# The last 256 tokens of an attention block, worked in two halves

### What does this kernel compute?

```python
h = _layernorm(x) * (1 + ca) + sa                  # x: (2, 2048, 128)
for head in range(8):                              # 16 dimensions each
    q_h, v_h = relu(h @ enc_q[head]), relu(h @ enc_v[head])
    dist = jnp.sqrt((diff * diff * m_h).sum(axis=-1) + 1e-08)   # to 64 earlier tokens
    neg_d, loc = jax.lax.top_k(-dist, 32)
    infl = jnp.exp(dist_of_the_32)
    infl = infl / (infl.sum(axis=-1, keepdims=True) + 1e-08)
    context = jnp.einsum('btk,btkd->btd', infl, neighbor_v)
    heb_ctx = q_unit @ (hebb_U[head] @ hebb_V[head])
    out[head] = q_h * (context + gate * 0.1 * heb_ctx)
x = x + ga * (concat(out) @ decoder)
h = _layernorm(x) * (1 + cb) + sb
x = x + gb * (ffn(h) + bias)
```

### Which lines change?

The three turns behind the last block are gone. The last turn has an order of its own on every engine. GpSimd no longer weighs the last group: VectorE does it span by span, each right behind its last round. The last block's tokens are laid out so that its tile 0 holds the tokens of the first two groups of all streams and tile 1 those of the last two. Denominators, context, gate and decoder product are made for each half apart; the first half's are called ahead of the last group's transposes. For the last half the query is multiplied into the reciprocal and into the gate part. The residual of the last four tiles is added by VectorE from a product in token order, the moments of the second norm are taken there by `bn_stats` and `bn_aggr`, and VectorE writes the last four tiles. They are stored in three transfers.

```diff
+            def gate_product_half():
+                pool.wait_ge(heb_ready, SUPERS)
+                g.tensor_tensor(of_streams(QG[:]), half(G[:], 1), streams(Q, column(LAST) + HQ, HQ),
+                                ALU.mult).then_inc(qg_ready, 1)
+            def based(count, first, tiles):
+                pool.wait_ge(last_x1_ready, count)
+                g.tensor_tensor(X1R[:, first:first + tiles], X1[:, first:first + tiles],
+                                XTR[:, 2:3].to_broadcast([P, tiles, D]), ALU.add).then_inc(last_x1r_ready, 1)
+            def last():
+                n = NU * LAST
+                weigh(n - 1, 3)
+                distance(n, 0)
+                expand(n + 3)
+                weigh(n, 0)
+                distance(n + 1, 1)
+                gate(LAST - 1)
+                hebbian(LAST - 1)
+                refined(LAST - 1)
+                weigh(n + 1, 1)
+                distance(n + 2, 2)
+                scaled(LAST - 1)
+                gated(LAST - 1)
+                gate(LAST)
+                weigh(n + 2, 2)
+                distance(n + 3, 3)
+                hebbian(LAST)
+                gate_product_half()
+                refined_half()
+                gated_half()
+                pool.wait_ge(xtr_copied, 1)
+                based(2, 0, 2)
+                based(3, 2, 1)
+                based(4, 3, 1)
...
+            def denominator_half():
+                act.wait_ge(half_den_ready, 1)
+                a.activation(half_ln[:], pDh[0], ACT.Ln, bias=eps[:, 1:2]).then_inc(half_ln_ready, 1)
+                a.activation(half_den[:, 0], pDh[0], ACT.Identity, bias=eps[:, 1:2]).then_inc(half_den_copied, 1)
+                act.wait_ge(half_ln_ready, 1)
+                a.activation(half_r[:, 0], half_ln[:], ACT.Exp, scale=-1.0).then_inc(half_r_ready, 1)
+                act.wait_ge(half_context_ready, 1)
+                a.activation(half_c[:], pCh[0], ACT.Copy).then_inc(half_c_copied, 1)
+            def last_rstd_tiles(step, first, tiles):
+                at = slice(first, first + tiles)
+                act.wait_ge(last_stats_ready, step)
+                a.activation(last_lnv[:, at], mv2[:, at, 1], ACT.Ln, bias=eps[:, 0:1]).then_inc(last_lnv_ready, 1)
+                act.wait_ge(last_lnv_ready, step)
+                a.activation(last_rstd[:, at], last_lnv[:, at], ACT.Exp, scale=-0.5).then_inc(last_rstd_ready, 1)
+            def last():
+                n = NU * LAST
+                left_out(n - 1, 3)
+                scores(n + 1, 1)
+                result(LAST - 3)
+                ln_distance(n, 0)
+                distance(n, 0)
+                decay(n, 0)
+                weights_t(n - 1, 3, LAST - 1)
+                query_norm(LAST - 1)
+                act.wait_ge(xtr_product, 1)
+                a.activation(XTR[:].rearrange("p c d -> p (c d)"), pXTR, ACT.Copy).then_inc(xtr_copied, 1)
+                left_out(n, 0)
+                scores(n + 2, 2)
+                residual_t(LAST - 2)
+                ln_distance(n + 1, 1)
+                distance(n + 1, 1)
+                decay(n + 1, 1)
+                inverse_norm(LAST - 1)
+                denominator(LAST - 1)
+                weights_t(n, 0, LAST)
+                left_out(n + 1, 1)
+                scores(n + 3, 3)
+                rstd(LAST - 2)
+                ln_distance(n + 2, 2)
+                distance(n + 2, 2)
+                decay(n + 2, 2)
+                normed_ff(LAST - 2)
+                weights_t(n + 1, 1, LAST)
+                values(LAST)
+                query_norm(LAST)
+                left_out(n + 2, 2)
+                residual_t(LAST - 1)
+                ln_distance(n + 3, 3)
+                distance(n + 3, 3)
+                decay(n + 3, 3)
+                inverse_norm(LAST)
+                denominator_half()
+                result(LAST - 2)
+                weights_t(n + 2, 2, LAST)
+                act.wait_ge(last_turned, GB - 1)
+                a.activation(WT[:, LAST % 2, 3 * GB:4 * GB - 1].rearrange("p k s t h -> p k (s t h)"),
+                             pW[1][:, 0:GB - 1], ACT.Copy).then_inc(last_wt_copied, 1)
+                last_rstd_tiles(1, 0, 2)
+                last_rstd_tiles(2, 3, 1)
+                last_rstd_tiles(3, 2, 1)
...
-            def last_product():
-
-                dve.wait_ge(context_ready, SUPERS)
-                dve.wait_ge(o_ready, LAST)
-                dve.wait_ge(heb_ready, SUPERS)
-                then(v.tensor_scalar(DEN[:], pD, 1e-8, None, ALU.add))
-                then(v.reciprocal(RD[:], DEN[:]))
-                then(v.tensor_tensor(CR[:], pC, RD[:], ALU.mult))
-                then(v.tensor_tensor(CG[:], CR[:], G[:], ALU.add))
-                need(dve, base_ready, LAST)
-                v.tensor_tensor(O[:].rearrange("p (s t) -> p s t", s=NS), CG[:].rearrange("p (s t) -> p s t", s=NS),
-                                streams(Q, column(LAST), SQ), ALU.mult).then_inc(last_o_ready, 1)
+            def last_round():
...
+                def weigh(k):
+                    dve.wait_ge(group_taken, GB * n + k + 1)
+                    at = u * GQ + k * QB
+                    v.scalar_tensor_tensor(W[:, u * GB + k, at:at + SPAN], R[:, u % 2, k], TAKEN, Y[:, u % 2, k],
+                                           ALU.is_le, ALU.mult).then_inc(last_weighed, 1)
+                for k in range(GB):
+                    closest(k)
+                taken(0)
+                taken(1)
+                dve.wait_ge(decay_ready, n + 1)
+                dve.wait_ge(wt_ready, n - 3)
+                weigh(0)
+                taken(2)
+                weigh(1)
+                taken(3)
+                weigh(2)
+                weigh(3)
+            def residual(j):
+                dve.wait_ge(last_y_ready, j + 1)
+                v.tensor_tensor(X1[:, j], pY4[j], X[:, 2 * LAST - 2 + j], ALU.add).then_inc(last_x1_ready, 1)
+            def turned_residual(c):
+                dve.wait_ge(xtr_copied, 1)
+                dve.wait_ge(last_x_ready, c + 1)
+                v.tensor_tensor(half_x1t[:, c], pXh[c], XTR[:, c], ALU.add).then_inc(last_x1t_copied, 1)
+            def moments(j):
+                dve.wait_ge(last_x1_ready, j + 1)
+                then(v.bn_stats(stats2[:, j], X1[:, j]))
+            def moved(j):
+                return v.bn_aggr(mv2[:, j], stats2[:, j])
+            def finished(j):
+                return v.scalar_tensor_tensor(LOUT[:, j], pZ4[j], last_rstd[:, j:j + 1], X1R[:, j], ALU.mult, ALU.add)
+            def finish():
+                buf = LAST % 2
+                dve.wait_ge(last_turned, GB)
+                v.tensor_copy(WT[:, buf, SLOTS - 1].rearrange("p s t h -> p (s t h)"), pW[0][:, 0]).then_inc(last_wt_copied, 1)
+                residual(0)
+                residual(1)
+                moments(0)
+                moments(1)
+                moved(0)
+                moved(1).then_inc(last_stats_ready, 1)
+                dve.wait_ge(half_den_ready, 2)
+                then(v.tensor_scalar(half_den[:, 1], pDh[1], 1e-8, None, ALU.add))
+                then(v.reciprocal(half_r[:, 1], half_den[:, 1]))
+                then(v.tensor_tensor(of_streams(half_rr[:, 1]), of_streams(half_r[:, 1]),
+                                     streams(Q, column(LAST) + HQ, HQ), ALU.mult))
+                dve.wait_ge(last_z_ready, 1)
+                dve.wait_ge(last_x1r_ready, 1)
+                dve.wait_ge(last_rstd_ready, 1)
+                finished(0)
+                finished(1).then_inc(last_out_ready, 1)
+                dve.wait_ge(half_context_ready, 2)
+                then(v.tensor_tensor(half_cr[:, 1], pCh[1], half_rr[:, 1], ALU.mult))
+                dve.wait_ge(qg_ready, 1)
+                v.tensor_tensor(half_o[:, 1], half_cr[:, 1], QG[:], ALU.add).then_inc(half_b_ready, 1)
+                residual(2)
+                residual(3)
+                moments(3)
+                moved(3).then_inc(last_stats_ready, 1)
+                turned_residual(0)
+                turned_residual(1)
+                moments(2)
+                moved(2).then_inc(last_stats_ready, 1)
+                dve.wait_ge(last_z_ready, 3)
+                dve.wait_ge(last_x1r_ready, 3)
+                dve.wait_ge(last_rstd_ready, 2)
+                finished(3).then_inc(last_out_ready, 1)
+                dve.wait_ge(last_rstd_ready, 3)
+                finished(2).then_inc(last_out_ready, 1)
...
+            def half_context(c):
+                if c == 0:
+                    pe.wait_ge(scores_copied, GROUPS - 1)
+                    pe.wait_ge(wt_copied, GROUPS - 2)
+                else:
+                    pe.wait_ge(half_den_copied, 1)
+                    pe.wait_ge(half_ln_ready, 1)
+                    pe.wait_ge(wt_copied, GROUPS - 1)
+                    pe.wait_ge(last_wt_copied, 2)
+                    pe.wait_ge(qh_copied, SUPERS)
+                ones = co("parity").rearrange("p (e c) -> p e c", e=2)
```

(205 more changed lines are left out.)

39 lines of the change are left out of this document (30 added, 9 removed).

### What does the profiler show before the change?

How to read it: one execution, slowest core, us unless ns; L and a number is a source line. 1 busy time by engine, 2 the same in 40 slices (tenths; PEclk the granted TensorE clock), 3 DMA queues, 4 the chain that set the end, 5 groups by cost and what they waited for, 6 DMA issues and landing times. The chain is left out here.

```text
span 387.9 us, 14497 instructions
## 1 busy us (share of the span) xinstructions
PE 306.3 (79%) x4798; PEld 212.4 (55%) x4798; DVE 361.2 (93%) x3193; ACT 275.8 (71%) x761; POOL 260.9 (67%) x354
## 2 busy tenths in 40 slices
PE   1885679796997879697878788787969787877695
PEld 1464446563664647465555555564746565555363
DVE  5699989999999999999999999999999999999821
ACT  2754786679795867777777778686767777777733
POOL 3277789857695867677785949586767678593710
PEclk9988999899999999999999999999999999999769
DMA  8200000000000000000000000000000000000000
GB/s 286 95 2 3 2 2 4 2 3 3 16 3 16 3 16 3 16 2 16 4 17 2 7 12 2 17 3 16 2 16 3 16 3 16 4 16 1 3 15 27
DMA packets 4395, 6.71 MB, mean 17 GB/s; under 512 B 480, under 2 KB 2784, under 8 KB 4320
## 3 DMA queue, kind: packets, MB, share of 16 engines
q1 hardware_dynamic: 3456, 4.20, 3.2%
q10 hardware_dynamic: 864, 1.59, 1.1%
HBM read 3.68 MB, written 2.10 MB: 15 GB/s over the span
## 5 line engine op out<-in xcount | busy, mean ns | idle before, releaser
L924 DVE MATCH_REPLACE8 R<-top,R 128x67 f32<-128x67 f32 x768 | 152.8, 204 | 0.0
L921 DVE MAX8 top<-R 128x8 f32<-128x67 f32 x768 | 115.4, 206 | 0.0
L420 POOL TENSOR_TENSOR W<-Y,U 128x268 f32<-128x268 f32 x64 | 48.3, 755 | 88.6 <-issue 83.5
L1125 PE MATMUL bank<-CO,W 128*128 128x128 f32 x256 | 42.7, 290 | 53.7 <-POOL W L420 53.7
L402 POOL TENSOR_TENSOR A<-Q,HM 128x512 f32<-128x512 f32 x63 | 68.1, 1081 | 2.4 <-DVE MH L851 1.9
L635 ACT ACTIVATE U<-R,eps 128x268 f32<-128x268 f32 x64 | 33.3, 520 | 41.7 <-DVE R L924 41.6
L1125 PEld LDWEIGHTS bank<-CO,W 128*128 128x128 f32 x256 | 27.2, 142 | 64.8 <-POOL W L420 63.3
L623 ACT ACTIVATE Y<-Y,eps 128x268 f32<-128x268 f32 x64 | 33.3, 521 | 38.1 <-POOL Y L408 37.9
L924 DVE MATCH_VALUE_LOAD R<-top,R 128x8 f32 x768 | 53.9, 70 | 0.0
L924 DVE MATCH_REPLACE8 R<-first,S 128x67 f32<-128x67 f32 x256 | 50.9, 204 | 0.0
L1087 PEld LDWEIGHTS bank<-Q,A 128*32 128x32 f32 x2048 | 40.0, 112 | 13.1 <-issue 0.7
(11 more groups left out here) (149 smaller groups left out, 581.7 us busy)
## 6 DMA issues: line engine op xcount, KB each, us to landing
X<-x SPq DMA_DIRECT2D x8, 256.0 KB, 7.2
out<-OUT SPq DMA_DIRECT2D x16, 128.0 KB, 1.7
WE<-weights ACTq DMA_DIRECT2D x1, 369.5 KB, 5.9
WE<-weights ACTq DMA_DIRECT2D x1, 320.0 KB, 7.8
CO<-consts ACTq DMA_DIRECT2D x1, 320.0 KB, 8.4
CO<-consts ACTq DMA_DIRECT2D x1, 281.5 KB, 6.8
WE<-weights ACTq DMA_DIRECT2D x1, 193.0 KB, 4.1
CO<-consts ACTq DMA_DIRECT2D x1, 64.0 KB, 4.5
```

What stands on the lines that cost most here:

```text
L420: g.tensor_tensor(frame, Y[:, u % 2], U[:, u % 2], ALU.mult).then_inc(weights_ready, 1)
L921: v.max(found[:, k], src[:, u % 2, k]).then_inc(top8_found, 1)
L924: v.match_replace(R[:, u % 2, k], found[:, k], src[:, u % 2, k], TAKEN).then_inc(marked if r < ROUNDS - 1 else group_taken, 1)
L1125: last = t.transpose(pW[u % 2][:, k], W[:, u * GB + k], ident)
```

### How fast was the old version?

| what | before |
|---|---|
| device time, median of 3 (lowest, highest) | 389.74 us (389.57, 390.54) |
| device time of the profiled execution | 389.72 us |
| span of the profiled execution | 387.9 us |
| VectorE busy | 361.2 us (93%) |
| TensorE busy | 306.3 us (79%) |
| ScalarE busy | 275.8 us (71%) |
| GpSimd busy | 260.9 us (67%) |

### Did it help?

Change in run time: -1.5%.

The changed kernel takes 383.69 us, the median of four runs (383.37 to 384.24), beside 389.65 us for the kernel before (389.37 to 390.54): the ratio is 0.9849, with a 95% interval from 0.9834 to 0.9864. That is 6.0 us less. The profiled execution has a span of 382.1 us, 5.8 us under the 387.9 of before.

The account below looks back on a forecast made before the run. VectorE's selection rounds bound most of the span; the change shortens only the drain behind them. Products near 371.5 us plus 8.6 us end the span near 380.1, 7.8 less: 382.0 us by device time, 8 in 10 between 379.2 and 384.6.

Parts of the forecast that it names:

- The change can only shorten this drain: After VectorE's last selection step at 367.5 us: the change acts only on the 20.4 us up to the span's end.
- would have to wait: VectorE's last rounds, held until the last group's old decay is ready, put at about 367.9 us instead of 365.8.
- ScalarE's queue is now the longest: Last stretch: query norms, values and transposed residual stand ahead of the last decay on ScalarE, moving it to about 367.9 us.
- the decay's time: Old decay of the last group on ScalarE, ready at 365.8 us before, put at about 367.9.
- The second half's products: TensorE's products for the last block's second half, put near 371.5 us, behind last transposes starting near 370.4.
- the half clock: TensorE near the last transposes and second half's products: perhaps at half clock, as seen from 365 to 370 us.
- the second term: From the start of the second half's products to the end of the span, landing included: 8.6 us.
- The products, reciprocal and two tiles: Start of the drained chain: denominators 1.0 us, addition, reciprocal and scaling 1.5, two finished tiles 0.5.
- gating, decoder product, residual and moments: Middle of the drained chain: gating 0.6 us, decoder product 0.4, residual and moments 0.7.
- the second product with its norm: Near the end of the drain, behind the turned residuals: 1.0 us for second product and norm.
- one last tile: Last step of the drain before the store's landing: 0.3 us for a single tile.
- The way to a slower time: Reordered ScalarE and GpSimd queues hold back a score copy, stalling the bounding rounds: about 392 us; slower given 0.03.

### Why was the prediction right, and which of its terms were too small?

The prediction was 382.0 us, 379.2 to 384.6; measured were 383.7. The direction and the main mechanism held, a shorter drain through half of the products and a shorter norm. The reason given for the wait ahead of it missed, and the gain is 6.0 us where 7.8 were forecast.

The main cause of the measured outcome: behind VectorE's last round of selection the kernel only drains, and this drain went from 21.8 us to 16.1. The last block's products, reciprocal and gating stand in it for half of their tokens: from the start of the denominators to the gated values it took 7.6 us and takes 4.0. What follows no longer stands behind another block's norm and is shorter itself: from the gated values to the last written tile it took 6.3 us and takes 3.5. The start of the denominators came 0.6 us later and gave that much back.

The runs price the parts. With the products and the gating of the last block halved alone in the kernel before, it took 387.5 us, 2.0 less. With the norm, product and store of the block before the last left out alone it took 390.6, 1.0 more; in its profile the drain up to the last copy was 0.4 us shorter, and the store behind it landed 1.6 us later than usual, for a reason that no run shows. With both it took 386.5, 3.0 less. So the halving is the largest of the priced parts, and clearing out the other block pays only beside it: the halved products ended in a wait for the other block's result copy, and the block removed alone mostly left TensorE idle. With the first half's products put back behind the last transposes, the changed kernel took 385.9 us, 2.25 more, 1.3 of them in the drain.

That leaves 2.8 us between 386.5 and the changed kernel's 383.7. Putting the second moments of the last two tiles back on ScalarE in the changed kernel cost 1.1 us (0.8 in the profile). VectorE writing the result at once, instead of ScalarE's scaling, TensorE's addition and ScalarE's copy, is worth another 1.1 us by the rows of two profiles: from the end of the reciprocal root to the last written tile it is 1.8 us in the kernel with both parts left out (381.14 to 382.98) and 0.75 in the changed one with the moments back on ScalarE (381.18 to 381.93). The rest no run takes apart. In it, the changed kernel starts its denominators 6.5 us behind the last round's start and the kernel with both parts left out after 5.3; the last product took 1.24 us in the one and 2.08 in the other, both at half clock for all or most of it. How much of the 6.0 us is the clock's is an estimate from rows, some 0.4; no run sets it by itself.

Point by point:

- "The change can only shorten this drain" held. The last round starts at 365.99 us, against 366.11 before.
- VectorE "would have to wait" for the last decay held, 1.39 us of it. The reason given, that "ScalarE's queue is now the longest", missed: ScalarE had its earlier steps done at 365.6 us and stood still for 1.26 us until GpSimd had the last distances. GpSimd made these behind the last gate, for which it had waited 1.58 us for ScalarE's query norms, and behind the third group's weights. With the distances made ahead of that gate and ScalarE's order unchanged, both waits were gone, the decay was there at 367.2 us, and the kernel took 382.4 us, 1.3 less. That the decay's time, 367.9 forecast and 368.3 measured, came out so near was luck in part.
- The second half's products were put at 371.5 us; they started at 372.49. This is the first term that was too small, by 1.0 us. The decay came 0.4 us later than forecast, the transposes began at 370.85 instead of 370.4, and they took 1.06 us at half rate; in the kernel with the distances made earlier the same four took 0.60. I had named the half clock as possible and had not charged it.
- From there to the end I had added up 8.6 us, and it was 9.6. This is the second term. The products, reciprocal and two tiles came to 3.4 us instead of 3.0, gating, decoder product, residual and moments to 1.8 instead of 1.7, the turned residuals to 0.4 instead of 0.5. The largest miss is the last product and what follows it. I gave 1.0 us to the second product with its norm and 0.3 to one last tile. The product alone took 1.24 us, with a granted clock of 0.50 from 378 to 380 us; in the kernel with the distances made earlier it took 0.87. And both tiles waited for it, so two of them came behind it, 0.61 us.
- The way to a slower time, that the reordered queues hold back a score copy and stall VectorE's rounds (about 392 us), did not come about: the last round began 0.1 us earlier than before.

The halved steps on VectorE paid less than half. An addition or product on 256 columns took 0.42 us before and on 128 columns takes 0.29. The Trainium skill ("VectorE: DVE Perf Modes", in the section on the TRN2 errata) gives (N + 151) / 0.96 ns for such a step in fp32, as an estimate 424 ns at 256 and 291 at 128; the trace agrees with both (424 ns, and 281 to 294), although some of these steps read PSUM. The reciprocal went from 1.75 to 0.95 us.

### What carries over to other kernels?

Work that only the last block's tail holds is worth halving, if its first half has a place under an engine that still bounds. Before counting such a gain, look for the second chain beside it that ends at the same place, here another block's norm: each alone paid 2.0 us or nothing, both 3.0. And a wait in front of the tail costs time, though the engine that waits is 96% busy over the span. Follow it back past the first engine named: VectorE waited for ScalarE, ScalarE for GpSimd, which was 69% busy, and one call moved there gave 1.3 us.

### What did the runs show of the hardware?

Less work in the tail saved almost nothing. With the block before the last left out, the transposed residual was there 1.2 us earlier, and the last copy ended only 0.25 us earlier. TensorE was busy for 0.18 us of the 3 us while VectorE gated, and then the granted clock fell: it was 0.66 over the next 3.5 us, and 0.50 from 381 to 383, that is 1.2 GHz instead of 2.4. The same centred product took 2.07 us where it had taken 1.13 with the other block's products ahead of it at clock 1.00. In the kernel with the halving as well it took 2.08, again behind idle time of TensorE. The Trainium skill ("TensorE: Matmul & The Clock Gate", Part 1) says that the gate knows only two levels, and that it follows how busy the engine has been; the trace agrees with the two levels, since the stretches of one microsecond that no change falls into read 1.00 or 0.50.

The products in 32 columns hardly felt it. The second half's denominators took 1.14 us in the changed kernel at 372.49, where the granted clock was 0.50, and the first half's took 1.14 us at 364.96, where it was 1.00.

Two things stay open: why the last store landed in 3.3 us instead of 1.7 in the profile without the block before the last, and why largely the same code ahead of it reached the last round between 365.4 and 366.9 us in the eight profiles. The second is as large as some of the differences told here, so these are read from the last round on as well as from the times.
